# Edge-weight stage of a graph network: POOL issues row gathers and cell scatters alternately, slot by slot

### Which function is being tuned?

```python
h = jnp.maximum(_layernorm(x), 0.0)
# first layer
h1 = relu(h[row] @ W1[:d] + h[col] @ W1[d:] + b1)
mask = sigmoid(h1 @ W2 + b2)[:, 0]
seg_sum = segment_sum(mask, row)
w = mask / (seg_sum[row] + 1e-09)
agg = segment_sum(w[:, None] * h[col], row)
out_emb = where(deg > 0, 0.5 * h + 0.5 * agg, h)
x = x + relu(out_emb @ Wl + bl)
# second layer: four times h = relu(segment_max(h[src], dst) @ W + b + h @ R)
```

### What does the change do?

POOL's loop over the tiles goes slot by slot: slot j of tile u is gathered, then slot j of tile u - 5 is scattered, and where one tile has more slots than the other, the rest follow alone. All waits, all indices and all semaphores stay; the wait for the values of tile u - 5 now stands behind the first gather of tile u instead of behind its last.

```diff
-                def gather_tile(u):
+                def gather_slot(u, j):
                     at, after = A_PLACES[u]
-                    if after > 0:
+                    if j == 0 and after > 0:
                         pool.wait_ge(logit_made, after)
-                    for j in range(CAP[u]):
-                        g = FIRST[u] + j
-                        if g >= A_RING and g % 2 == 0:
-                            pool.wait_ge(taken, allowed_at(CAP, g, 0))
-                        pool.indirect_dma_start(ring[:, at + j, :], None, table_a,
-                                                bass.IndirectOffsetOnAxis(near[:, u, j:j + 1], 0)
-                                                ).then_inc(landed[u % A_FLOWS], 16)
-
-                def store_tile(u):
-                    pool.wait_ge(value_made, u + 1)
-                    for j in range(FIRST[u], FIRST[u] + CAP[u]):
-                        pool.indirect_dma_start(mask_cells, bass.IndirectOffsetOnAxis(cell[:, j:j + 1], 0),
-                                                value[:, j:j + 1], None).then_inc(cells_stored, 16)
+                    g = FIRST[u] + j
+                    if g >= A_RING and g % 2 == 0:
+                        pool.wait_ge(taken, allowed_at(CAP, g, 0))
+                    pool.indirect_dma_start(ring[:, at + j, :], None, table_a,
+                                            bass.IndirectOffsetOnAxis(near[:, u, j:j + 1], 0)
+                                            ).then_inc(landed[u % A_FLOWS], 16)
+
+                def store_slot(u, j):
+                    if j == 0:
+                        pool.wait_ge(value_made, u + 1)
+                    at = FIRST[u] + j
+                    pool.indirect_dma_start(mask_cells, bass.IndirectOffsetOnAxis(cell[:, at:at + 1], 0),
+                                            value[:, at:at + 1], None).then_inc(cells_stored, 16)
 
                 for u in range(TILES + A_BEHIND):
-                    if u < TILES:
-                        gather_tile(u)
-                    if u >= A_BEHIND:
-                        store_tile(u - A_BEHIND)
+                    gathers = CAP[u] if u < TILES else 0
+                    stores = CAP[u - A_BEHIND] if u >= A_BEHIND else 0
+                    for j in range(max(gathers, stores)):
+                        if j < gathers:
+                            gather_slot(u, j)
+                        if j < stores:
+                            store_slot(u - A_BEHIND, j)
```

### Where does the old version spend its time?

How to read it: one execution, slowest core, us unless ns; L and a number is a source line. 1 busy time by engine, 2 the same in 40 slices (tenths; PEclk the granted TensorE clock), 3 DMA queues, 4 the chain that set the end, 5 groups by cost and what they waited for, 6 DMA issues and landing times. The chain is left out here.

```text
span 5430.9 us, 51538 instructions
## 1 busy us (share of the span) xinstructions
PE 3866.3 (71%) x16588; PEld 1779.9 (33%) x16588; DVE 4208.0 (77%) x6920; ACT 859.9 (16%) x2423; POOL 3148.8 (58%) x3096
## 2 busy tenths in 40 slices
PE   6790015655556552998898598887998798878987
PEld 5540012222222210444444243443443343433433
DVE  7969948666666662888888598888888798879987
ACT  0010001000000002767677210001000100010000
POOL 0120033777777775333344377776777677767777
PEclk9999957887778775999999799998999899989998
DMA  5719636444444443999999655445444444444443
GB/s 208 313 39 420 285 92 182 146 141 129 142 128 143 126 116 66 193 193 195 191 192 194 136 148 137 139 133 131 135 133 133 128 133 132 139 124 146 136 139 98
DMA packets 362432, 846.23 MB, mean 156 GB/s; under 512 B 99643, under 2 KB 176401, under 8 KB 361985
## 3 DMA queue, kind: packets, MB, share of 16 engines
q0 software_dynamic: 139184, 316.03, 27.8%
q1 hardware_dynamic: 173586, 436.97, 22.9%
q10 hardware_dynamic: 49392, 89.94, 5.5%
HBM read 600.33 MB, written 242.36 MB: 155 GB/s over the span
## 5 line engine op out<-in xcount | busy, mean ns | idle before, releaser
L2291 PE MATMUL c_wide<-c_choice,c_parts 128*128 128x512 fp8e4 x8232 | 1879.3, 387 | 277.0 <-DVE c_odd L2376 137.9
L2165 POOL DMA_INDIRECT c_ring<-table,near x1288 | 1283.1, 996 | 446.3 <-issue 319.7
L2291 PEld LDWEIGHTS c_wide<-c_choice,c_parts 128*128 128x128 bf16 x8232 | 796.3, 99 | 1330.6 <-DVE c_odd L2376 199.0
L2376 DVE TENSOR_TENSOR c_even<-c_even,c_wide 128x1024 f32<-128x1024 f32 x672 | 816.8, 1216 | 7.5 <-DVE c_far L2454 1.3
L2376 DVE TENSOR_TENSOR c_odd<-c_odd,c_wide 128x1024 f32<-128x1024 f32 x644 | 782.9, 1216 | 49.0 <-PE c_wide L2291 46.5
L1448 PE MATMUL a_wide<-a_choice,a_parts 128*128 128x512 fp8e4 (+1 forms) x2058 | 489.4, 388 | 368.2 <-DVE a_hidden L1531 349.1
L1853 PE MATMUL b_agg<-b_mass,b_h_row 128*128 128x512 f32 (+1 forms) x1372 | 595.4, 572 | 165.5 <-DMA b_mass<-masks 165.0
L1814 ACT ACTIVATE b_mass<-b_onehot,mask_r 128x128 f32<-128x128 bf16 x2058 | 625.5, 387 | 260.0 <-DVE b_onehot L1876 259.9
L1327 POOL DMA_INDIRECT a_ring<-table_a,near x430 | 465.3, 1082 | 287.4 <-issue 112.8
L1792 POOL DMA_DIRECT2D b_mass<-masks x343 | 296.9, 866 | 543.2 <-ACT b_mass L1814 529.8
L1334 POOL DMA_INDIRECT masks<-a_value,a_cell x430 | 473.8, 1102 | 131.1 <-issue 130.5
(11 more groups left out here) (320 smaller groups left out, 3614.6 us busy)
## 6 DMA issues: line engine op xcount, KB each, us to landing
c_choice<-chosen SPq DMA_DIRECT2D x196, 896.0 KB
masks<-n_zeros SPq DMA_DIRECT2D x196, 784.0 KB, 20.2
b_mass<-masks POOLq DMA_DIRECT2D x343, 448.0 KB, 7.5
a_pick_row<-picks ACTq DMA_DIRECT2D x343, 256.0 KB
chosen<-a_choice SPq DMA_DIRECT2D x49, 896.0 KB
c_ring<-table,near POOLq DMA_INDIRECT x1288
c_source<-table SPq DMA_DIRECT2D x28, 448.0 KB, 6.1
a_ring<-table_a,near POOLq DMA_INDIRECT x430, 3.8
```

Of the source, the lines that this page charges most:

```text
L2165: pool.indirect_dma_start(ring[:, at + j, :], None, table1[layer % 2], bass.IndirectOffsetOnAxis(of_u[:, j:j + 1], 0)).then_inc(landed[n % ...
L2291: last = pe.matmul(wide[q][:, lo_c:hi_c], parts[:, s, part, :], choice[e][:, s % CHUNK, lo_c:hi_c], start=(part == 0), stop=(part == 2))
L2376: dve.tensor_tensor(side[:, :], side[:, :], found, ALU.max).then_inc(taken, 1)
```

### What were the times without the change?

| | us |
|---|---|
| median of 3 runs (lowest, highest) | 5432.94 (5430.55, 5436.77) |
| profiled execution, its time / its span | 5432.94 / 5430.9 |
| busy over the span: PE / DVE / ACT / POOL | 3866.3 / 4208.0 / 859.9 / 3148.8 |
| from 921 to 2046 us (1125 us): PE / DVE / ACT / POOL busy | 635.03 / 737.13 / 31.51 / 860.17 |
| from 2046 to 2090 us (44 us): PE / DVE / ACT / POOL busy | 1.99 / 2.77 / 1.19 / 33.56 |
| granted PE clock in these two stretches, share of full | 0.79 / 0.50 |

### Faster or slower?

The edit hardly moved the run time (+0.2%).

| | us |
|---|---|
| before, median of 28 runs beside the changed kernel | 5436.70 |
| changed, median of 28 runs (lowest, highest) | 5447.61 (5439.24, 5455.54) |
| ratio, 95% interval | 1.002 [1.0014, 1.0026] |
| profiled execution: span before / after | 5430.9 / 5447.7 |

The changed kernel is 10.9 us slower (5447.61 - 5436.70). The profiled executions differ by 16.8 us; 12.5 us of that lie in the stage that the change touches: the stage's last scatter starts at 2110.39 us instead of 2097.86. What follows it takes 3337.3 us instead of 3333.0 (span less start of the last scatter).

The account below looks back on a forecast made before the run. The prediction took POOL's issuing to bound the kernel where the change acts; 16 us of added switching less 5 us of saved waits made 11 us more, so 5443 us, range 5423 to 5465.

Parts of the forecast that it names:

- Every microsecond of POOL counts: In the changed stage, the next stage begins only after POOL's last scatter, at 2097.86 us, long after DVE is done.
- The switching term: In POOL's gathers and scatters: 236 more pairs, each costing 0.07 us more, 16 us added.
- The saving: POOL's gather bursts wait less for `taken`: 5 us saved of 26 us real waits, most ahead of the first store.
- The way to the other side: On POOL, switching cost hidden or gone in steady alternation, all 26 us of waits gone: 5407 us; faster by over 0.2%: 0.14.

Follow-up runs that it names:

- turns of two: The changed kernel with POOL issuing two gathers, then two scatters, and so on, instead of one of each; 5452.18 us, ratio 1.0021 to the kernel before.

### Why was the prediction right?

The forecast was 5443 us, made of 16 us for more changes of kind less 5 us of waits, so 11 us slower than before (with the three runs' 5432.94 us this makes 5444, not 5443); the kernel took 5447.61 us, 10.9 us slower than the kernel before beside it (5436.70). The interval of the ratio, 1.0014 to 1.0026, lies across the bound of 0.2% between "no change" and "slower", which had been given 0.44 and 0.42. The mechanism was right; that the size came out to a tenth of a microsecond was luck, since both terms were too large and the measured sum holds microseconds that neither names.

- **The main cause: alternating gathers and scatters makes POOL's issues longer, and POOL paces this stage.** Undisturbed, a gather takes 0.941 us behind two gathers, and 0.974 behind a scatter in alternation; a scatter 0.958 us behind two scatters, and 0.971 in alternation. A pair costs 0.046 us more (0.044 from the trace's nanoseconds). Over the stage POOL's undisturbed time, its issues at the length they have with nothing in their way, grew from 785.7 to 794.4 us in one pair of profiles and from 785.9 to 794.2 in another: 8.3 to 8.7 of the 10.9 us. With whole bursts kept and only the gathers made at least as late as by the change, the kernel took 5437.33 us (0.9994 of before, [0.9985, 1.0003]). With alternation kept and no gather later than before, it took 5452.86 us (1.0019, [1.001, 1.0029]). So the order of kinds alone brings the whole slowdown. That lateness costs nothing isn't shown: the kernel with late gathers in bursts had 6 to 8 us less of waits than the kernel before and was only 3.0 us faster.
- **"Every microsecond of POOL counts": shown.** With 49 scatters left out of the changed kernel, the stage's last scatter came 61.5 us earlier, 1.25 us each, and the whole kernel took 5387.62 us, 60 us less. Behind the first scatter (999.4 us before, 989.7 after) no idle time ahead of a gather or scatter was over 0.32 us, so nothing but the issues themselves set the stage's end. The forecast also said that DVE was done long before, without a row for it; in the trace DVE's last operation of the stage ends at 2055.1 us, 43 us ahead of the last scatter:

```profile
2054.95 0.15 DVE L1541 TENSOR_SCALAR mask_r<-a_mask_turned 128x3 f32<-128x3 f32 x1
```

- **The switching term was about twice too large.** The forecast charged 0.07 us for each of 236 more pairs, 16 us. It took the length of the first issue behind a whole burst of the other kind as the price in alternation. In bursts the second issue pays as well (0.960 us for the second gather against 0.941 from then on, 0.972 for the second scatter against 0.958), so one gather burst and one scatter burst together already pay 0.10 us for their two changes; in steady alternation the first issue is a little cheaper (0.974 against 0.990 for a gather) and there is no second. With turns of two, half the changes of kind, the kernel took 5452.18 us (1.0021), no less than with turns of one. The right charge was 8 to 9 us.
- **The saving was small, as forecast, and smaller.** 5 us of gathers' waits for the step counter (`taken`) were expected to go. All real waits for it, 26 us before, lie ahead of the first scatter, where nothing can be put between the gathers. The change brings the first scatter forward past two of them, 2.50 and 0.81 us in the sixth tile, and those went: 2.7 us beyond the gaps. The others differ a little from profile to profile, so the sum fell by 2.4 us in one pair of profiles and by 0.8 in the other. The later bursts, which the change spreads out, were not waiting at all.
- **The way to the other side did not come.** The forecast's strongest rival, switching free in steady alternation and 26 us of waits gone, would have given 5407 us; neither happened: a pair in alternation costs 0.046 us more, and some 23 us of the waits are still there.
- **What stays open.** 8.5 us of switching less 0.8 to 2.7 us of waits is 6 to 8 us; the runs measured 10.9. The two errors of the forecast partly cancel (16 against 8.5, 5 against under 3), and the 3 to 5 us left over make up the rest of the agreement. The stretching of POOL's issues (their time beyond the undisturbed length, found beside DVE's work) differed by 6.5 us in the first pair of profiles and 0.8 us in the second, with kernels in bursts at 113 to 119 us and kernels in turns at 118 to 120. It may add 2 us or so on average; seven profiles do not settle that. The interval of the ratio itself spans 7.6 to 14.1 us.

### What carries over to other kernels?

When one engine's issues follow each other with only the fixed gap, spreading them out has no wait to remove: first look for real waits beyond that gap, and where they lie. If there are none, the order within the queue is a cost item too; here indirect DMAs of one kind were better kept together, and having fewer of them was worth far more (1.25 us each). Read the price of a change of kind from several issues behind it, not only from the first.

### What did the runs show of the hardware?

- **Changing between gather and scatter costs POOL time, and the second issue behind a change still pays.** In the kernel before, means of undisturbed issues (from printed hundredths; the nanoseconds give values within 0.004 us of these): gathers 0.990 us as the first behind a burst of scatters, 0.960 the second, 0.941 from then on; scatters 0.982, 0.972, 0.958. In steady alternation it is 0.974 and 0.971. The forecast expected the cost, but not that it reaches the second issue and eases in steady alternation.
- **Beside some of DVE's operations POOL's issues take longer, 14% over the stage (113 us on 786).** It goes almost wholly with two operations; this is read from what overlaps in time, and no run took them away. In the kernel before, of 822 issues those without any DVE operation beside them (272) took 0.956 us on average and those with only the maximum `a_hidden` from PSUM (49) 0.953, and none was over 1.05. Nor was any of the 29 beside the sum on `a_ring` alone (`tensor_tensor`, both inputs in SBUF, 0.970) or of the 8 beside the reduction alone (0.960). Of 24 beside the comparison `a_choice` alone 21 were over 1.05 (mean 1.289), of 274 beside a comparison and a maximum 184 (1.210), and of 71 that touched the product on `a_ring` (`scalar_tensor_tensor`) and one of its fp32 neighbours 52 (1.317 and 1.320). The changed kernel shows the same. Leaving out 49 scatters did not lower the stretched time (125.1 us against 119.6), which fits that it goes with DVE's work. From the timeline of the changed kernel:

```profile
1515.90 1.49 DVE L1590 TENSOR_TENSOR a_ring<-a_ring,a_own_b 128x1280 f32<-128x1280 f32 x1 [4.57 <-DMA a_ring<-table_a,near]
1516.50 1.73 POOL L1326 DMA_INDIRECT a_ring<-table_a,near  x1 [0.30 <-issue]
1517.42 1.49 DVE L1592 SCALAR_TENSOR_TENSOR a_ring<-a_ring,a_w_row 128x1280 f32<-128x1280 f32 x1
...
1521.52 1.36 POOL L1334 DMA_INDIRECT masks<-a_value,a_cell  x1 [0.30 <-issue]
1522.01 0.74 DVE L1524 TENSOR_SCALAR a_choice<-a_pick_row,one_up 128x1024 fp8e4<-128x1024 bf16 x1
```

  The gather of 1516.50 runs beside the sum first, then meets the start of the product, and takes 1.73 us; the scatter, which a comparison meets in its middle, takes 1.36 instead of 0.98.

  Of the 294 issues over 1.05 us in the kernel before, all but one met the comparison or the product on `a_ring`. The one left met the subtraction on `a_source` (also a `tensor_tensor`, with one fp32 and one bf16 input from SBUF) and the start of the sum:

```profile
942.90 1.08 DVE L1512 TENSOR_TENSOR a_source<-a_source,a_parts 128x896 f32<-128x896 f32 x1
943.11 1.70 POOL L1327 DMA_INDIRECT a_ring<-table_a,near  x1 [0.30 <-issue]
943.90 1.75 DVE L1587 TENSOR_TENSOR a_ring<-a_ring,a_own_b 128x1536 f32<-128x1536 f32 x1
```

  That gather took 1.69 to 1.70 us in each of the eight profiles. What sets this `tensor_tensor` apart from the sum on `a_ring` stays open. The Trainium skill, page "SBUF — State Buffer", section "Who interferes with whom", says that a `tensor_scalar` in a 2-port mode holds a port pair that GpSimd needs and that on Trainium2 a reduction never contends, and infers that a `tensor_tensor` doesn't hinder the making of descriptors. The comparison's and the reduction's rows agree (mean 1.289 and 0.960 us); which mode the comparison ran in the trace doesn't show. The sum on `a_ring` fits the inference (0.970 us), and the gather of 1.70 us beside the subtraction does not.
- The stretched time, 113 to 120 us of POOL's 900, is over ten times the cost of the change, and it lies on the path of this stage, since POOL has no waits there that could absorb it. Removing it was not tried.
